# An attention and mixture-of-experts layer: prologue order, placement of aux tasks in the slots, and issue order of feature rows

### What does this kernel compute?

```python
xn = layernorm(x)
# attention: H = 16 heads of 16, 8 splats each
scores = einsum('bhid,bhjd->bhij', q, k) / sqrt(hd)
std_out = out_proj(softmax(where(mask, scores, neg)))
gauss = exp(-0.5 * sum(diff * diff, -1) / scales ** 2)        # per head, token, splat
dirp = tanh(einsum('bhsnd,hnd->bhsn', diff, dirn))
splat = einsum('bhin,bhjn->bhij', amp * qg, kg) + strength * einsum('bhin,bhjn->bhij', amp * qg * qd, kg * kd)
gsa_out = out_proj(softmax(where(mask, scores + sensitivity * splat, neg)))
attn = (1 - blend) * std_out + blend * gsa_out
# experts
s = sqrt(softplus(xn @ gate_w.T)); top-2 of s + gate_b; weights normalised
y = sum over the two experts (silu(x W1) * (x W3)) W2 ; shared = (silu(x Ws1) * (x Ws3)) Ws2
out = x + attn + y + shared
```

### What does the change do?

In the prologue TensorE computes the gate logits before the v projections, and VectorE copies them out ahead of the first maxima. ScalarE's copies and splits of the features of k are in another order. The third parts with numbers 2 and 3 go from VectorE to GpSimd, after VectorE's prologue; those numbered 4 and 5 go from GpSimd to VectorE. Of group 0's 16 maxima over the second half of the rows, 8 stay in the prologue and 8 go into slots 0 to 3 of group 0, with their shift in slot 4. ScalarE gets one extra small exponential after its last gate function, and waits for four of the third parts where it waited for eight.

In the groups, maxima are put only in slots whose number isn't a multiple of 4. The tasks of an expert start two experts per 12 slots with more slots between them. Feature rows of the next group are issued two a slot from slot 0 (before: one a slot from slot 2), and q and k rows of the group after it one a slot from slot 10 (before: from slot 0).

```diff
--- before.py
+++ after.py
@@ -167,7 +167,7 @@
         gath_in = [sem(f"gath_in{n}") for n in range(NT)]
         y_out = sem("y_out")
         ident_ready, block_ready = sem("ident_ready"), sem("block_ready")
-        second_rest, second_part = sem("second_rest"), sem("second_part")
+        second_rest, second_part, late_thirds = sem("second_rest"), sem("second_part"), sem("late_thirds")
         zeros_out, wide_ready = sem("zeros_out"), sem("wide_ready")
         own_in, own_plain, own_plain_read, own_full, own_read = (
             sem(n) for n in ("own_in", "own_plain", "own_plain_read", "own_full", "own_read"))
@@ -180,7 +180,7 @@
         PRO = [("xnT", (k, tq)) for tq in range(NC) for k in range(KD)]
         PRO += [("proj", (s, m, tc)) for m in range(KD) for s in range(2) for tc in range(NC)] + [("par", 0)]
         PRO += [("feat", (s, tc, w)) for s in range(2) for tc in range(NC) for w in range(2)]
-        PRO += [("v", n) for n in range(NT // 2)] + [("gate", 0)]
+        PRO += [("gate", 0)] + [("v", n) for n in range(NT // 2)]
         EMPTIES = {"xnT": "act", "par": "dve", "gate": "dve", "proj": "act", "feat": "act", "v": "v"}
         PB = 5
         pro_act, pro_dve = sem("pro_act"), sem("pro_dve")
@@ -196,7 +196,7 @@
         SPLIT_ORDER = [(0, 0), (1, 0), (0, 1), (1, 1), (2, 0), (2, 1), (3, 0), (3, 1)]
-        POOL_THIRDS = (4, 5, 6, 7)
+        POOL_THIRDS = (6, 7, 2, 3)
         def factor(n, m):
             return C1 if (n, m) == (2, 0) else 1.0
@@ -229,23 +229,36 @@
         SG = 4
         G0, G1 = 2, 6
         EG = E // (G1 - G0)
-        maxima = spread(max0, 0, 5) + [(8, ("shift", 0))] + spread(max1, 6, 20) + [(22, ("shift", 1))]
-
-        def chain(tasks, each, at):
-            return [(1 + 21 * f // each + n, (k, at + f)) for f in range(each) for k, n in tasks]
+
+
+        def spread_late(tasks, first, last):
+            late = [n for n in range(first, last + 1) if n % 4]
+            return [(late[len(late) * n // len(tasks)], t) for n, t in enumerate(tasks)]
+
+        maxima = spread_late(max0, 0, 6) + [(9, ("shift", 0))] + spread_late(max1, 7, 20) + [(22, ("shift", 1))]
+        LATER = 8
+        first_rest = [(n // 2, ("pre", t)) for n, t in enumerate(max1[LATER:])] + [(4, ("pre", ("shift", 1)))]
+        first_maxima = spread_late(max0, 5, 9) + [(12, ("shift", 0))] + spread_late(max1, 10, 20) + [(22, ("shift", 1))]
+
+        def chain(tasks, at):
+            return [(n + 12 * (f // 2), (k, at + f)) for f in range(4) for k, n in tasks[f % 2]]
+        SHARED = ((("sgu", 2), ("shT", 5), ("sy", 6)), (("sgu", 7), ("shT", 9), ("sy", 10)))
+        EXPERT = ((("xT", 0), ("gu", 2), ("hT", 5), ("y", 6)), (("xT", 5), ("gu", 7), ("hT", 9), ("y", 10)))
         PLAN = []
         for g in range(NG):
-            lists = [[(10, ("oT", 0))]]
+            lists = [[(11, ("oT", 0))]]
             if g:
-                lists.append([(2, ("oT", 1))])
+                lists.append([(3, ("oT", 1))])
+            else:
+                lists.append(first_rest)
             if g < NG - 1:
-                lists.append(maxima)
+                lists.append(maxima if g else first_maxima)
             if g == 0:
                 lists.append(spread([("route", k) for k in range(ROUTE)], 1, 22))
             if g < G0:
-                lists.append(chain((("sgu", 0), ("shT", 2), ("sy", 3)), SG, g * SG))
+                lists.append(chain(SHARED, g * SG))
             elif g < G1:
-                lists.append(chain((("xT", 0), ("gu", 1), ("hT", 3), ("y", 4)), EG, (g - G0) * EG))
+                lists.append(chain(EXPERT, (g - G0) * EG))
             if g == NG // 2:
                 lists.append([(14, ("rows", (0, 0))), (18, ("rows", (0, 1)))])
             if g == NG - 2:
@@ -257,7 +270,7 @@
             PLAN.append(slotted(*lists))
         END = [("oT", 1), ("rows", (1, 1)), ("out", (TC, 1)), ("out", (TC + 2, 1))]
         PRE0 = max0 + [("shift", 0)]
-        PRE1 = max1 + [("shift", 1)]
+        PRE1 = max1[0:LATER]
         AB = 3
         UNBANKED = ("add", "route")
         CUM = 4
@@ -265,7 +278,8 @@
         sequence = [(-1, t) for t in PRE0 + PRE1]
         for g in range(NG):
             for slot_tasks in PLAN[g]:
-                sequence += [(g, t) for t in slot_tasks if t[0] not in UNBANKED or t == ("route", CUM)]
+                sequence += [(-1, t[1]) if t[0] == "pre" else (g, t) for t in slot_tasks
+                             if t[0] not in UNBANKED or t == ("route", CUM)]
         sequence += [(NG, t) for t in END]
         order_of = {key: n for n, key in enumerate(sequence)}
         assert len(order_of) == len(sequence)
@@ -363,7 +377,10 @@
             link(nc.gpsimd.iota(iota_s[:, :, :], [[0, NT], [CAP, E]], base=0, channel_multiplier=0,
                                 allow_small_or_imprecise_dtypes=True))
             nc.gpsimd.tensor_copy(dump[:, :, :], iota_i[:, :, :]).then_inc(consts, 1)
+
             for at in POOL_THIRDS:
+                if at == POOL_THIRDS[2]:
+                    pool.wait_ge(late_thirds, 1)
                 third_of(at)
             def gather(e):
@@ -467,7 +484,6 @@
             for j in range(12, N_F - 1):
                 load_feature_row(sp, 0, 0, j, f_in[0])
             sp.dma_start(w2_sb[:, WB - 1, :, :], ws2.rearrange("(k p) d -> p k d", p=I2)).then_inc(ws_in, 16)
-            shift_rows(-1, 1, 0)
             def expert_in(e):
                 sp.dma_start(w13_sb[:, e % WB, :, :], w13[e, :, :].rearrange("(k p) i -> p k i", p=P)).then_inc(w_in[e % WB], 16)
@@ -478,6 +494,8 @@
                     for kind, a in tasks:
                         if kind == "shift":
                             shift_rows(g, a, g + 1)
+                        elif kind == "pre" and a[0] == "shift":
+                            shift_rows(-1, a[1], 0)
                         elif kind == "y":
                             sp.wait_ge(aux_free, count_of("y", a))
                             sp.dma_start(ye_d[a * CAP:(a + 1) * CAP, :], ye[:, a % YB, :]).then_inc(ye_out[a % YB], 16)
@@ -493,10 +511,14 @@
                     if g and at == 0:
                         sp.wait_ge(gsa_ready, g * NU)
-                    if g + 2 < NG and at < N_QK:
-                        load_qk_row(sp, g + 2, (g + 2) % QB, at, qk_in[(g + 2) % QB])
-                    if g + 1 < NG and 2 <= at < 2 + N_F:
-                        load_feature_row(sp, g + 1, (g + 1) % 2, at - 2, f_in[(g + 1) % 2])
+                    if g + 1 < NG:
+                        for j in range(2 * at, min(2 * at + 2, N_F)):
+                            load_feature_row(sp, g + 1, (g + 1) % 2, j, f_in[(g + 1) % 2])
+                    if g + 2 < NG and 0 <= at - 10 < N_QK:
+                        if at == 10 and g == 1:
+                            for late in (2, 3):
+                                sp.wait_ge(part_done[late], 1)
+                        load_qk_row(sp, g + 2, (g + 2) % QB, at - 10, qk_in[(g + 2) % QB])
             for g, n in ((NG - 1, 0), (NG - 1, 2), (NG, TC), (NG, TC + 2)):
                 sp.wait_ge(aux_free, place(g, ("out", (n, 2 if n < TC else 1)))[1])
                 sp.dma_start(out[n * P:(n + 2) * P, :].rearrange("(n p) d -> p n d", p=P), acc[:, n:n + 2, :]).then_inc(y_out, 16)
@@ -579,25 +601,29 @@
                     evacuate(("feat", (0, tc, w)))
                 part1(2 + tc)
             part0(4)
+            for w in range(2):
+                evacuate(("feat", (1, 0, w)))
             part0(5)
-            for tc in range(NC):
-                for w in range(2):
-                    evacuate(("feat", (1, tc, w)))
-                part1(4 + tc)
-            for at in (6, 7):
-                part0(at)
-            for at in (6, 7):
-                part1(at)
+            part1(4)
+            for w in range(2):
+                evacuate(("feat", (1, 1, w)))
+            part0(6)
+            part1(5)
+            part0(7)
+            part1(6)
+            part1(7)
+            act.wait_ge(gate_dve, 1)
+            A(g_[2][:, :, :], g_[1][:, :, :], ACT.Exp, scale=-1.0).then_inc(gate_act, 1)
             for n in range(NT // 2):
                 evacuate(("v", n))
-            act.wait_ge(gate_dve, 1)
-            A(g_[2][:, :, :], g_[1][:, :, :], ACT.Exp, scale=-1.0).then_inc(gate_act, 1)
             act.wait_ge(gate_dve, 2)
             A(g_[4][:, :, :], g_[3][:, :, :], ACT.Ln).then_inc(gate_act, 1)
             act.wait_ge(gate_dve, 3)
             A(g_[10][:, :, :], g_[11][:, :, :], ACT.Sqrt).then_inc(gate_act, 1)
-            for at in range(8):
+            A(TMP, GG, ACT.Exp)
+
+            for at in range(4, 8):
                 act.wait_ge(part_done[at], 1)
             for g in range(NG):
                 for p, (ic, jb) in enumerate(PAIRS):
@@ -802,6 +828,7 @@
             pe.wait_ge(consts, 1)
             needed = pe.value_load(wide[0:1, 0:1], min_val=0, max_val=1)
             with pe.If(needed > 0):
+                pe.wait_ge(pro_dve, N_DVE)
```

(36 more changed lines are left out.)

### What did one profiled run look like?

One profiled execution on the slowest core, in us unless ns is written; L12 is line 12 of the kernel. 1 busy time (PEld: TensorE's weight loads), 2 busy tenths in 40 slices (PEclk: granted clock), 3 DMA queues, 4 the chain that ended last, 5 costly groups with the idle time before them and its releaser, 6 DMA issues.

```text
span 397.8 us, 6179 instructions
## 1 busy us (share of the span) xinstructions
PE 331.2 (83%) x2172; PEld 170.9 (43%) x2172; DVE 234.1 (59%) x613; ACT 192.7 (48%) x277; POOL 66.2 (17%) x82
## 2 busy tenths in 40 slices
PE   0999198588978999899978987999979999989974
PEld 0643075244434444444444443554535445434442
DVE  4566745768764754566446654584657646865322
ACT  1798721444534454445533553354445536857630
POOL 6200530000017630000000000010000004720000
PEclk9999777579999999999999999899999999999995
DMA  6328433050434333445543554346453333540011
GB/s 214 118 27 103 77 40 54 1 78 3 58 66 98 48 63 46 105 114 127 127 98 82 142 151 98 54 115 135 114 125 107 63 48 89 130 91 0 2 54 53
DMA packets 27330, 33.01 MB, mean 83 GB/s; under 512 B 6593, under 2 KB 20097, under 8 KB 27297
## 3 DMA queue, kind: packets, MB, share of 16 engines
q1 hardware_dynamic: 23745, 28.32, 34.1%
q0 software_dynamic: 2128, 4.22, 3.8%
q10 hardware_dynamic: 1424, 0.04, 0.2%
HBM read 15.60 MB, written 4.28 MB: 50 GB/s over the span
## 4 chain that ended last, share of the span: by engine, by line
PE 67%; DVE 15%; ACT 9%; DMA 4%; issue 3%; SPq 1%; DVEq 0%; ACTq 0%
PE ps L791 16%; PE ps L719 8%; PE ps L762 7%; ACT arena_p L610 6%; DVE mx L1065 6%; PE ps L692 5%; PE ps L774 5%; PE ps L728 5%; PE ps L650 3%; DMA stage<-gap_scratch 2%; PE ps L747 2%; PE ps L669 2%; PE ps L732 2%; PE ps L765 1%; PE ps L709 1%
## 5 line engine op out<-in xcount | busy, mean ns | idle before, releaser
L610 ACT ACTIVATE arena_p<-ps 128x1024 f32<-128x1024 f32 (+1 forms) x192 | 145.8, 811 | 87.8 <-PE ps L774 63.6
L1065 DVE TENSOR_REDUCE mx<-ps 128x1 f32<-128x512 f32 (+3 forms) x160 | 91.7, 591 | 60.7 <-PE ps L694 44.8
L791 PE MATMUL ps<-arena_p,v_full 128*32 128x512 f32 (+3 forms) x768 | 71.9, 492 | 0.6 <-ACT arena_p L610 0.6
L692 PE MATMUL ps<-stage 96*128 96x512 bf16 (+3 forms) x160 | 56.6, 369 | 8.3 <-DVE mx L1061 4.1
L762 PE MATMUL ps<-stage 98*128 98x512 bf16 (+1 forms) x192 | 50.9, 332 | 7.7 <-ACT arena_p L610 7.0
L774 PE MATMUL ps<-stage 98*128 98x512 bf16 (+1 forms) x192 | 46.5, 332 | 12.3 <-DMA stage<-gap_scratch 7.0
L615 ACT ACTIVATE small<-ps 128x176 f32<-128x176 f32 x24 | 7.6, 317 | 67.2 <-PE ps L719 67.2
L370 POOL DMA_INDIRECT wt<-xn_scratch,ids_sb x16 | 15.2, 949 | 146.3 <-PE ps L709 141.6
L791 PEld LDWEIGHTS ps<-arena_p,v_full 128*32 128x32 f32 x768 | 20.1, 109 | 34.3 <-issue 29.1
L692 PEld LDWEIGHTS ps<-stage 96*128 96x128 bf16 x160 | 15.6, 99 | 44.5 <-issue 24.8
L728 PE MATMUL ps<-arena_o,small 88*128 88x256 f32 x96 | 26.0, 393 | 5.4 <-DVE small L1088 5.3
(11 more groups left out here) (189 smaller groups left out, 418.5 us busy)
## 6 DMA issues: line engine op xcount, KB each, us to landing
w_sb<-in_w_dram SPq DMA_DIRECT2D x16, 352.0 KB
stage<-split SPq DMA_DIRECT2D x48, 96.0 KB
stage<-split SPq DMA_DIRECT2D x48, 64.0 KB
arena_o<-in_w_dram SPq DMA_DIRECT2D x16, 176.0 KB
stage<-split SPq DMA_DIRECT2D x80, 32.0 KB
ye_scratch<-wt SPq DMA_DIRECT2D x16, 128.0 KB, 2.3
stage<-split SPq DMA_DIRECT2D x32, 48.0 KB
acc<-in_x_dram SPq DMA_DIRECT2D x2, 512.0 KB, 4.6
```

The lines of the kernel that those rows point to most:

```text
L610: A(to, ps[:, 1 + 2 * s:3 + 2 * s, off:CH], ACT.Exp, scale=SCALE).then_inc(done, 1)
L692: ins = M(b[:, 0:n1 - n0], lhs, ks[0:KR, pr, h, n0:n1], start=True, stop=not diag)
L791: ins = M(ps[c:c + 2 * HD, 0, off:CH], v_full[:, jb + s, g * GH + h, :], of, start=jb + s == 0, stop=end)
L1065: V.reduce_max(mx[:, it // TC, h, it % TC, pc:pc + 1], b[:, 0:n1 - n0], AX.X).then_inc(aux_free, 1)
```

### How long did it take before?

| what | value |
|---|---|
| median of 3 runs | 406.73 us (400.78 to 407.89) |
| profiled execution, own time | 399.62 us |
| its span | 397.8 us |
| TensorE busy | 331.2 us (83%) |
| VectorE busy | 234.1 us (59%) |
| ScalarE busy | 192.7 us (48%) |
| GpSimd busy | 66.2 us (17%) |
| chain that ended last | PE 67%, DVE 15%, ACT 9%, DMA 4%, issue 3% |

### What was predicted before the run?

The prediction took TensorE to bound the groups and mostly wait at the prologue's end. Prologue -12.5, group 0 +5.5 and groups -9.5 gave -16.5 us, from 406.7 to about 390 us, between 381 and 398.

### What happened to the run time?

Run time went down by 6.4%.

The changed kernel takes 377.73 us (median of 4 runs, 376.9 to 378.75) where the kernel before takes 407.31 us (median of 4, 400.78 to 410.28). The ratio is 0.9357, with a 95% interval of 0.9229 to 0.9484. Of the kernel before it counts only the two executions within 1.5% of the fastest (400.78 and 406.73 us), and so compares means of 377.8 and 403.8 us, while the two medians differ by 29.6 us. The profiled execution took 378.75 us, its span 376.9 us, against 399.62 and 397.8 us before.

The account below looks back on a forecast made before the run.

Parts of the forecast that it names:

- The groups: Middle groups: half of 19.3 us of TensorE waits attacked by earlier feature rows and wider chains, counted as 9.5 us gained.
- feature rows that are issued earlier: Groups: with wider chains, attack TensorE's waits for last feature row (7.0 us), ScalarE (7.0) and expert's copy (5.3).
- the strongest way to a slower kernel: Groups: q and k rows from slot 10 land late, 2.5 us in six groups; near 412 us; slower by over 2%: 0.03.
- The prologue: Prologue's end: gate matmuls moved, eight reductions gone, other gains; first exponential about 12.5 us earlier, near 67.
- three other things: Prologue: earlier gate logits, earlier exponential table load, VectorE's feature work no longer beside two GpSimd subtractions; 5 us together.
- the earlier load of the exponential's table: Prologue, ScalarE: exponential's table loaded earlier, one of three things estimated at 5 us together.
- Given back in group 0: Group 0: eight reductions (4.07 us) return to busy VectorE, two GpSimd subtractions run beside it; 5.5 us lost.
- The sum of -16.5 us: Whole kernel: prologue -12.5, group 0 +5.5, groups -9.5 us, from 406.7 to about 390.
- faster by over 2%: Whole kernel: chance 0.85 of this outcome, against 0.12 within 2% and 0.03 slower by over 2%.

### Why the prediction had the direction right and the size of one term, and part of its cause, wrong

**The main cause.** The aux tasks (the side tasks of TensorE between the attention's matmuls: row maxima, shifts, expert steps) stand in other slots of the groups, and this is worth 17.1 us. With both these slots and the order of the row loads put back in groups 1 to 7 the kernel took 395.2 us; with the order of the loads alone put back it took 378.1, and changed in full 377.7. With the slots alone put back it took 400.5 us, since the new order of the loads does harm in the old slots. The change of slots works by two routes. The larger is SyncE. It issues all row loads of the next groups, one after another in one program, between waits for the experts' outputs. In the kernel before, the output of a group's fourth expert stood in slot 20, the very slot in which SyncE has to issue the last feature row. The timeline of the kernel before at the end of a group (start, us, engine, line, operation, idle time before it and what ended it):

```profile
201.37 0.42 DVE L1092 COPY wt<-ps 128x256 f32<-128x256 f32 x1
...
201.81 0.35 SPq L483 DMA_DIRECT2D ye_scratch<-wt  x1
...
202.21 0.43 SPq L473 DMA_DIRECT2D w_sb<-in_w_dram  x1
...
203.01 0.31 SPq L474 DMA_DIRECT2D arena_o<-in_w_dram  x1
...
203.38 0.27 SPq L311 DMA_DIRECT2D stage<-gap_scratch  x1
...
206.42 0.61 PE L774 MATMUL ps<-stage 98*128 98x512 bf16 x2 [2.27 <-DMA stage<-gap_scratch]
```

VectorE copies the expert's output until 201.79; only then SyncE stores it, issues two weight loads, and at 203.38 the last feature row of the next group. TensorE, out of other work, stood 2.27 us until the row was there. The Trainium skill, DMA: Bandwidth & Descriptors, section Anatomy of one DMA — SWDGE (gpsimd) path, says that any semaphore wait happens on the issuing sequencer before dispatch and that the DMA engines don't wait themselves. The section is on DMAs that GpSimd issues; these rows of SyncE agree with it, since the load is issued 1.6 us after the end of a wait for something that it doesn't read. In the changed kernel the fourth output stands in slot 22, behind all rows. With the old slots and the old order of loads, 395.2 us were measured; with the loads of each slot merely moved ahead of the slot's waits, 384.8, which is 10.4 us. The second route is where the maxima stand: with the changed kernel's maxima alone put back it took 384.6 us in place of 377.7, which is 6.9 us. TensorE's largest wait there was for VectorE ahead of the transposed shift (4.5 us between 132 and 290 us, none in the changed kernel). The two routes come to 17.3 us, near the 17.5 between 395.2 and 377.7. The changed prologue and group 0 bring the rest: the spans of the two traces that differ by them alone are 397.8 and 393.2 us, 4.6 apart.

**The groups: sized at 9.5 us, measured 15.5.** The prediction took half of three waits of the whole kernel: for the last feature row (7.0 us), for ScalarE before the standard scores (7.0) and for the expert's copy (5.3), 19.3 us in all. Half of that is 9.65, and no row gave the half: it was a guess. This is the term that was mis-sized. In the traces the stretch from group 1's first output to group 5's gained 14.9 us and the rest of the kernel 0.6. TensorE's waits in that stretch, before (137.9 to 305.5 us) and changed (132.5 to 285.2 us):

```profile
PE ps L774 <- DMA stage<-gap_scratch: 7.0, 3, 2.4
PE ps L762 <- ACT arena_p L610: 3.9, 7, 0.8
PE ps L697 <- DVE mhl L885: 2.7, 4, 1.4
PE ps L774 <- ACT arena_p L610: 2.5, 4, 0.7
PE ps L728 <- DVE small L1088: 2.1, 6, 0.4
...
PE ps L754 <- DVE mT L1107: 1.4, 4, 0.3
PE ps L788 <- ACT arena_p L636: 1.2, 3, 0.4
PE ps L754 <- DVE small L1116: 1.1, 4, 0.3
PE ps L718 <- DVE mx L1093: 0.8, 4, 0.2
```

The three waits of the sum fell from 13.0 to 2.3 us, by 10.7 and not by half. The waits that the sum left out (for VectorE ahead of the shift, for ScalarE ahead of the splat matmuls, and small ones) fell from 5.4 to 2.2 us. TensorE's busy time fell by 1.3 us, from 148.2 to 146.9, as the granted clock of one of the four periods was 0.96 and is 1.00. Together these are 15.2 us, near the 14.9 measured. What a lower clock adds can be more: with both the slots and the loads put back, moving only the loads ahead of SyncE's waits took 6.8 us of TensorE's waiting away and 5.0 us of its busy time, for the same matmuls, at a granted clock of 1.00 in place of 0.97, that is, with none of it left at the lower level of 1.2 GHz.

**What removes the wait for the row: named wrongly in part.** The prediction ascribed the end of this wait to feature rows that are issued earlier and to wider chains of the experts' tasks. With the old order of loads put back the kernel took 378.1 us, and no such wait came back in the middle groups, so issuing two rows a slot brings nothing. They even do harm where the tasks stand in their old slots: 400.5 us with the new order and 395.2 with the old, since the q and k rows are then the late ones (9.7 us of waits in three places, between 132 and 290 us). So late q and k rows, which the prediction had as the strongest way to a slower kernel, were a real mechanism, but the changed slots keep it away. What the wider chains did was to move SyncE's wait behind the last row.

**The prologue: 12.5 us forecast, 11.1 measured.** The first exponential came at 68.35 us in place of 79.49, and between 66.3 and 67.7 in five other traces with the same prologue. With all sixteen maxima in the prologue it came at 72.83, so the new order of the work gave 6.7 us and the eight maxima 4.5. The forecast had 8.64 us for the first (3.64 for the gate matmuls and an estimate of 5 for three other things) and 4.07 for the second. One of the three, the earlier load of the exponential's table, brought nothing. ScalarE's timeline, the kernel before and then the changed one:

```profile
77.87 0.31 ACT L598 ACTIVATE w_sb<-g_last 128x128 f32<-128x128 f32 x1 [5.41 <-DVE g_last L885]
78.20 1.28 ACT L610 ACT_TABLE_LOAD   x1
...
66.62 0.31 ACT L622 ACTIVATE w_sb<-g_last 128x128 f32<-128x128 f32 x1 [3.93 <-DVE g_last L916]
66.94 1.28 ACT L624 ACT_TABLE_LOAD   x1
```

In both kernels ScalarE waits for the end of VectorE's gate arithmetic (`g_last`), computes the last gate function, loads the table in 1.28 us and only then starts the first exponential. So VectorE's work up to that point sets the prologue's end, and it came 11.3 us earlier. How the 6.7 us divide among the gate matmuls' new place, the third parts and the rest was not separated.

**Given back in group 0: 5.5 us forecast, 5.7 measured, for another reason in part.** The prediction counted VectorE's reductions and the subtractions on GpSimd. That the sum came out so near is partly luck. VectorE was busy for 30.23 us in the window from group 0's copy to group 1's, 2.2 more than before, and the window grew by 4.7. TensorE's busy time grew by 5.5 us, for six more matmuls. Most of that busy time goes with a lower clock, 0.89 in this stretch where it was 1.00. TensorE's timeline in the changed kernel, then the same wait in the kernel before, and two windows of 5 us, one before and one changed (PE busy, granted clock in the third column from the end):

```profile
89.52 1.10 PE L754 MATMUL ps<-arena_o,small 88*128 88x256 f32 x4 [1.75 <-DVE small L1116]
...
107.96 1.95 PE L754 MATMUL ps<-arena_o,small 88*128 88x256 f32 x4 [2.17 <-DVE small L1116]
...
117.61 1.10 PE L728 MATMUL ps<-arena_o,small 88*128 88x256 f32 x4 [2.17 <-DVE small L1088]
...
115.00:120.00 5.00, 2.83 (x24) 1.51 (x25) 3.32 (x15) 1.25 (x3) 2.05 (x2) 1.00 0.41 119
...
110.00:115.00 5.00, 5.00 (x19) 2.51 (x21) 3.11 (x9) 1.00 (x3) 3.78 (x5) 0.51 0.57 164
```

In the changed kernel TensorE twice waits some 2 us for VectorE's copy of the shared expert, and the second time the same four matmuls take 1.95 us instead of 1.10. The granted clock was 1.00 from 85 to 90 us, 0.66 from 90 to 95, 0.81 from 105 to 110 and 0.51 from 110 to 115; before, it was 1.00 from 90 to 140. So the lower clock came behind the late copies. But the copies alone don't decide it: the kernel before has a wait of the same 2.17 us at the same step, its four matmuls take 1.10 us, and the clock stays at 1.00. The Trainium skill, TensorE: Matmul & The Clock Gate, section What's actually happening, describes a gate that is set by how busy the array has recently been. The fall behind each of the changed kernel's two waits agrees with that, and why none came behind the wait of the kernel before, these rows don't show. With all sixteen maxima in the prologue the same stretch took 43.6 us at a granted clock of 0.96, and the kernel 378.06 us, with group 1's copy at the same moment (132.45 and 132.54 us): the eight moved maxima gave all of their 4.5 us back.

**The range, 381 to 398 us, missed by 3.3 us on the low side.** The sum of -16.5 us fell short of the difference of the two profiled spans (-20.9) by 4.4: the groups gained 6.0 us more than counted, the prologue 1.4 less, and the rest is group 0. The other part lies in the kernel before. The sum was taken from 406.7 us while its rows came from an execution of 399.6, and the medians differ by 29.6 us, 8.7 more than the two spans. The kernel before ran between 398.6 and 410.3 us, long where its granted clock was low (398.56 us at 0.947, 410.05 at 0.920), and the changed kernel's four executions lie within 1.9 us, at 0.947 to 0.955. On another chip the median of the kernel before was 401.8 us (13 executions). So how much of the 29.6 us the change brings depends on which executions of the kernel before are counted; the 20.9 us of the spans are what the traces account for. A part of its spread can be seen: the clock fell behind one of its three waits for the last feature row in one trace and behind two in another, whose groups took 1.9 us longer. The changed kernel has no such wait in these groups. In which stretch the longest executions lose their time was not seen, as none has a trace; this stays open.

The way to a slower kernel was priced at 412 us: 2.5 us in each of six groups with all of the prologue's gain given back. From 406.7 us this comes to 421.7, not 412; 412.8 would be the sum from the span, 397.8.

The forecast of the direction (faster by over 2%, 0.85) held, and the sum's structure too: a gain in the prologue, half of it given back in group 0, and a gain in the groups. What failed is the size of the groups' term and what it was put down to.

### What carries over to other kernels?

An engine that issues prefetches in order is a resource with its own critical path: look at what it waits for just ahead of the last load of each stage. Here moving the loads ahead of a wait, with nothing else changed, was worth 10.4 us of 395, while reordering the loads among themselves was worth nothing or, in the wrong place, cost 5 us. When a stall of TensorE is priced, look also at the granted clock of the stretch behind it: in the middle groups 5.0 us of busy time went together with 6.8 us of waits, two of the clock's three falls standing behind those waits. It isn't a fixed price, since the same wait had a lower clock behind it in one trace and none in another. And work moved from the prologue into a stage where TensorE and VectorE already wait for each other can come back in full, as the 4.5 us of eight maxima did here.

### What did the runs show of the hardware that was not expected?

Waits of TensorE of only 1.4 to 2.7 us were in some places followed by a lower clock and in others not. In the changed kernel, waits of 1.75 and 2.17 us were followed by 5 us at a granted clock of 0.66 and 0.51. In the kernel before, a wait of 2.17 us at the same step was followed by 1.00. With the slots and loads put back, 0.63 followed a wait of 1.42 us (from 156 to 158 us), and 1.00 followed the same wait when only the loads were moved ahead.

One kernel's device time can be spread over 11 us (the kernel before, 398.6 to 410.1 us, 13 executions), longer as its mean granted clock is lower (0.947 to 0.920). The kernel with the old slots alone is spread over 3.0 us (10 executions), the one with both parts put back over 1.1 us (4 executions, too few to say that it has no long ones). And one execution of the kernel with the old order of loads took 479.16 us at a granted clock of 0.652, where its other three took 377.4 to 378.5.
